# Four SBUF buffers in place of two for the relu of odd less even scores

**Profile.** One profiled execution on the slowest core, in us unless ns is written; L12 is line 12 of the kernel. 1 busy time (PEld: TensorE's weight loads), 2 busy tenths in 40 slices (PEclk: granted clock), 3 DMA queues, 4 the chain that ended last, 5 costly groups with the idle time before them and its releaser, 6 DMA issues. The chain is left out here.

```text
span 988.1 us, 22363 instructions; the slowest of 8 cores (974.6 to 988.1 us)
## 1 busy us (share of the span) xinstructions
PE 843.6 (85%) x8460; PEld 351.8 (36%) x8460; DVE 710.5 (72%) x1698; ACT 641.3 (65%) x817; POOL 462.4 (47%) x538
## 2 busy tenths in 40 slices
PE   2984799999999999999986684869998999998862
PEld 1552333333333333333223542323343434332441
DVE  5746877887887888888555958497777788871297
ACT  1445689999998999999882233325556565667411
POOL 7246758787877787876782101380111122122100
PEclk9997789999999999999997776657889999998776
DMA  7399593484836363530504204314217212302021
GB/s 174 57 221 247 123 158 66 104 132 100 140 89 108 78 98 80 87 88 6 144 3 145 79 1 107 85 17 123 42 17 155 55 32 28 55 15 61 14 88 43
DMA packets 70650, 85.63 MB, mean 87 GB/s; under 512 B 22914, under 2 KB 43442, under 8 KB 70319
## 3 DMA queue, kind: packets, MB, share of 16 engines
q1 hardware_dynamic: 66383, 80.54, 39.0%
q10 hardware_dynamic: 3664, 3.41, 1.2%
q0 software_dynamic: 496, 0.26, 0.1%
HBM read 60.82 MB, written 22.09 MB: 84 GB/s over the span
## 5 line engine op out<-in xcount | busy, mean ns | idle before, releaser
L1382 POOL TENSOR_TENSOR Anear<-Agates,tabs 128x484 f32<-128x484 f32 (+2 forms) x256 | 240.1, 941 | 86.4 <-DVE Asc L1548 84.1
L1455 ACT ACTIVATE Aprob<-Asc 128x1024 f32<-128x1024 f32 x256 | 261.5, 1022 | 8.3 <-DVE Asc L1548 6.9
L1548 DVE TENSOR_TENSOR Asc<-Asc,Anear 128x484 f32<-128x484 f32 (+2 forms) x256 | 156.3, 611 | 87.6 <-PE Asc L1613 86.4
L1455 ACT ACTIVATE Cprob<-Csc 128x1024 f32<-128x1024 f32 (+4 forms) x176 | 150.4, 872 | 91.0 <-PE Csc L1605 90.7
L1746 PE MATMUL Aop<-Aprob,values 128*17 128x256 f32 (+2 forms) x2048 | 158.8, 385 | 4.5 <-issue 1.4
L1486 DVE CUSTOM_DVE_ANT_0 Aabove<-Amp,Aabove 128x512 f32<-128x512 f32 x230 | 157.2, 684 | 4.4 <-ACT Aabove L1432 2.1
L1432 ACT ACTIVATE Aabove<-Amp 128x512 f32<-128x512 f32 x230 | 137.8, 599 | 32.0 <-PE Amp L1622 13.1
L1351 POOL TENSOR_SCALAR_AFFINE_SELECT Cprob<-Cprob 128x512 f32<-128x512 f32 x64 | 40.6, 634 | 212.0 <-ACT Cprob L1455 211.9
L1498 DVE TENSOR_REDUCE Cmx<-Cmp 128x1 f32<-128x512 f32 (+2 forms) x164 | 108.1, 686 | 32.3 <-PE Cmp L1703 17.0
L1613 PE MATMUL Asc<-AQA,AKA 115*128 115x512 bf16 (+9 forms) x440 | 97.5, 325 | 4.5 <-ACT Aprob L1455 4.5
L1746 PE MATMUL Cop<-Cprob,next_v 128*17 128x128 f32 (+1 forms) x1728 | 97.4, 325 | 1.4 <-POOL Cprob L1351 1.1
(11 more groups left out here) (276 smaller groups left out, 1232.2 us busy)
## 6 DMA issues: line engine op xcount, KB each, us to landing
Agates<-gate SPq DMA_DIRECT2D x16, 1024.0 KB, 6.8
AQA<-q SPq DMA_DIRECT2D x35, 128.0 KB
o<-group_out SPq DMA_DIRECT2D x64, 64.0 KB, 2.1
item<-o SPq DMA_DIRECT2D x4, 1024.0 KB, 5.0
tabs<-skew SPq DMA_DIRECT2D x32, 121.0 KB, 5.7
AKA<-k SPq DMA_DIRECT2D x30, 128.0 KB
CQA<-q SPq DMA_DIRECT2D x30, 128.0 KB
q<-parts SPq DMA_DIRECT2D x4, 768.0 KB, 4.7
```

The costliest lines, as they stand in the source:

```text
L1382: pool.tensor_tensor(near[:, u % 2, 0:hi - lo], gates[:, g, lo:hi], tabs[:, hg * G + g, place], ALU.mult).then_inc(s_prod, 1)
L1455: act.activation(prob[:, j % 2, heads[0]:heads[-1] + 1, lo:], score_view(u, heads, lo), ACT.Exp).then_inc(s_exp, 1)
L1548: vec.tensor_tensor(sc[:, u % 2, lo:hi], sc[:, u % 2, lo:hi], near[:, u % 2, 0:hi - lo], ALU.add).then_inc(s_near, 1)
```

**Old kernel.**

- time, median of 3 runs: 990.07 us (987.46 to 1003.65)
- span of the profiled execution, slowest core (5): 988.1 us
- core 1: span, mean granted TensorE clock: 974.6 us, 0.915
- core 5: span, mean granted TensorE clock: 988.1 us, 0.889
- TensorE busy: 843.6 us (85%)
- VectorE busy: 710.5 us (72%)
- ScalarE busy: 641.3 us (65%)
- GpSimd busy: 462.4 us (47%)
- relu, ScalarE line 1432, 128x512: first at 93.7 us
- maximum, VectorE line 1486, 128x512: 94.5 to 474.9 us

**Reference program.**

```python
x = x + attn_a(layernorm(x))     # 16 heads of 16, 1024 tokens, gated relative-position bias
x = x + ffn(layernorm(x))        # int8-quantised product
x = x + attn_b(layernorm(x))     # causal
x = x + ffn(layernorm(x))

def attn_a(h):
    q, k, v = split_heads(h @ Wq.T + bq), split_heads(h @ Wk.T + bk), split_heads(h @ Wv.T + bv)
    gate = gate_a * (gate_b * gru_const - 1.0) + 2.0
    scores = q @ k.T / sqrt(16) + gate * pos_bias
    return softmax(scores) @ v @ Wo.T + bo
```

**Change tried.**

`above` has four buffers in place of two, and unit u uses buffer u % 4. The relu of unit u waits for the maximum of unit u - 4 in place of u - 2. TensorE's wait for a count of `s_max` that its start value does not yet exceed is left out (it had stood for two units of group 0).

```diff
+ABOVE = 4
...
-            above = sb("above", [P, 2, N // 2], F32)
+            above = sb("above", [P, ABOVE, N // 2], F32)
...
                 def odd_above(n, u):
                     act.wait_ge(s_diff, MU * n + u + 1)
-                    act.wait_ge(s_max, MAX_0 + MU * n + u - 1)
-                    act.activation(above[:, u % 2], pair_banks(n, u)[1], ACT.Relu).then_inc(s_above, 1)
+                    act.wait_ge(s_max, MAX_0 + max(0, MU * n + u - ABOVE + 1))
+                    act.activation(above[:, u % ABOVE], pair_banks(n, u)[1], ACT.Relu).then_inc(s_above, 1)
...
-                        vec.tensor_tensor_reduce(out=above[:, u % 2], in0=pair_banks(n, u)[0], in1=above[:, u % 2],
+                        vec.tensor_tensor_reduce(out=above[:, u % ABOVE], in0=pair_banks(n, u)[0], in1=above[:, u % ABOVE],
...
-                    if done_before(n, u) > -MAX_0:
+                    if done_before(n, u) > 0:
                         pe.wait_ge(s_max, MAX_0 + done_before(n, u))
```

More of the change, by code:

```diff
@@ L1021, in attend @@
         SU, MU = len(todo_s), len(todo_m)
-        assert MU % 2 == 0 and SU % 2 == 0
+        assert MU % 2 == 0 and SU % 2 == 0 and (causal or MU % ABOVE == 0)
         through = [sum(u[0] <= j for u in todo_s) for j in range(NT)]
```

**Predicted.** The prediction took TensorE to limit the opening's gain at the lower clock: 2.8 us from 9 pairs at full clock plus perhaps 0.3 us elsewhere, about 3 us off the kernel before, giving 987.0 us, range 982 to 992.5.

**After the run.** With four buffers the kernel takes 985.49 us (median of 20 runs) against 990.15 us for the kernel before (median of 20): 4.66 us less. Runs in which the cores of a die had a clearly lower granted clock are left out of the ratios and kept in the medians. The profiled execution has a span of 980.3 us on its slowest core, now core 4.

The account below looks back on a forecast made before the run.

Parts of the forecast that it names:

- The cause: Before the main loop, relu and maximum alternate through two SBUF buffers: two units cost 1.54 us, against 1.23 us at VectorE's pace.
- The bound of 4.9 us: Most the four buffers could gain in the whole kernel: 0.31 us off each of 16 pairs of first-group units.
- TensorE as the limit: In the opening at granted clock 0.56, TensorE is busy all 3.00 us for four units, so nearly nothing can be gained.
- the 14 us at the full clock: Part of the 25 us opening, holding about 9 pairs at 0.31 us each: 2.8 us gained.
- the 11 us at the lower level: Part of the 25 us opening where TensorE limits: perhaps 0.3 us gained.
- the term of about 3 us: Gain expected in the opening: 2.8 us at the full clock and perhaps 0.3 us from the rest.
- The main loop starts that much earlier: Maxima, their transposition and the shift's transfers follow in a chain, so the opening's gain of about 3 us moves the loop up.
- the later groups gain nothing: From the second group on, one PSUM pair is used and the relu's old wait is already met; ScalarE waits for TensorE alone, 4.0 us.
- The way to a slower kernel: Denser opening lowers the granted clock; 0.01 lost on the slowest core costs 5 us, ending near 992 us; over 2% slower: chance 0.01.

**Why the prediction was right in the outcome and wrong in some of its terms.**

**The cause was named rightly.** The prediction said that relu and maximum take turns through two SBUF buffers while the 32 maxima of the first group are made ahead of the main loop, at 1.54 us for two units, and that VectorE's own pace would be 1.23 us. That is the cause of the measured outcome: from the first relu to the last maximum the opening went from 25.52 to 20.59 us (medians of eight cores), 4.93 us, and with the first group's old wait put back, all else left changed, it is 25.49 us and the kernel takes 0.9995 (0.9977 to 1.0012) of the time before. The bound of 4.9 us (16 pairs at 0.31 us are 4.96) was met in full. The change as a whole gave 0.9956 (0.9939 to 0.9974), 4.66 us of 990.15, with 987.0 us forecast and 985.49 us measured.

**TensorE as the limit was wrong.** The prediction gave the 14 us at the full clock their 2.8 us and the 11 us at the lower level nearly nothing, since TensorE was busy 3.00 of 3.00 us there "for the same four units". The units were VectorE's four; TensorE did 53 matmuls in that stretch and 32 in the one before, since it was making up for 0.96 us in which it had stood still. Its units started 0.61 and 0.62 us apart there at a granted clock of 0.50, against the 0.77 us a unit of the two buffers. After the change they start 0.63 us apart on core 5 at 0.50, and VectorE is busy 2.80 of 2.80 us with its maxima 0.61 us apart. So the lower level held TensorE near its limit, but the limit lay at VectorE's pace, and the term of about 3 us should have been 4.9. The Trainium skill's page "Perfetto Trace Analysis", section "Identifying the Most-Contended Engine", says that a matmul's busy share is no good measure of how close TensorE is to its limit, because matmuls are pipelined. This case's traces agree: it was busy 3.00 of 3.00 us both where VectorE did four units (before) and where it did nearly five (after).

**"The main loop starts that much earlier" was half right.** The chain did move up, but three terms were left out, and they partly cancel. The split of the maxima into parts became 0.92 us shorter. The first units of the second group gained 0.35 us. And VectorE now waits for the selector tables on six of eight cores, 1.2 to 4.1 us, which it did on none before the change, so that the stretch to the first exponential grew by 1.36 us in all. With the two casts moved behind the next maxima that stretch fell from 8.10 to 6.05 us, and the kernel took 0.9934 (0.9909 to 0.9958) of the time before. -4.93, -0.92 and +1.36 make -4.5 us: the forecast of 3 us was nearer than its reasoning, by luck, since one term was too small by 1.9 us, another of 0.92 us was missing, and so was the wait, which went the other way.

**That the later groups gain nothing was right for the main loop, and missed 0.35 us ahead of it.** VectorE's idle time before its maxima in the main loop is 0.3 us before and after, and still 0.3 us when the longer distance is kept for the first group alone; that kernel took 0.9971 (0.9952 to 0.999). There TensorE writes the next differences only after the previous maximum, so the relu's wait is already met. But the first units of the second group use two pairs of PSUM banks, not one as the prediction had it, and there the old wait did hold a relu back: its fourth maximum came 0.89 us after the third before the change, 0.61 us with it, and 0.89 us again with the longer distance in the first group alone.

**The way to a slower kernel did not come.** It was that the denser opening lets the granted clock fall. The slowest core's mean granted clock in the profiled executions was 0.889 before and 0.905 after. These are single executions, and no run here ties the clock to the change.

**What to carry to other kernels.**

Where two engines hand buffers to each other, add one buffer's round (here 0.60 + 0.69 + about 0.25 us = 1.54 us) and divide it by the number of buffers: two give 0.77 us a unit, three give 0.51 us, below VectorE's 0.61 us, so three already free it; with three buffers the opening took 20.55 us. Do not take a busy TensorE for one at its limit at the pace you see: measure how far apart its units start (here 0.61 to 0.63 us at 1.2 GHz), see whether it was catching up, and ask whether the engine behind it was kept waiting. And when a stretch gets shorter, look in the orders of the engines just behind it for a wait on a transfer that it had hidden, above all one for data that is needed much later.

**What the runs showed of the hardware.**

A small VectorE operation took over three times as long (0.65 against 0.19 us) while GpSimd was working. Before the change, core 5, VectorE splits the maxima (timeline):

```profile
119.26 0.19 DVE L1167 TENSOR_TENSOR Amneg<-Azeros,Amx 128x32 f32<-128x32 f32 x1
119.49 0.93 DVE L1169 TENSOR_TENSOR Amparts<-Amneg,Azeros 128x32 bf16<-128x32 f32 x1
120.45 0.65 DVE L1171 TENSOR_TENSOR Amrest<-Amneg,Amparts 128x32 f32<-128x32 f32 x1
121.14 0.65 DVE L1175 TENSOR_TENSOR Amparts<-Amrest,Azeros 128x32 bf16<-128x32 f32 x1
121.82 0.19 DVE L1177 TENSOR_TENSOR Amparts<-Amrest,Amparts 128x32 bf16<-128x32 f32 x1
```

while GpSimd on the same core does:

```profile
119.31 1.07 POOL L1361 TENSOR_TENSOR item<-Aident_half,gall 128x512 bf16<-128x512 f32 x1 [2.01 <-DVE Amx L1486]
120.33 1.41 POOL L1382 TENSOR_TENSOR Anear<-Agates,tabs 128x306 f32<-128x306 f32 x2
```

The 0.93 us operation ends at 120.42, just behind GpSimd's first, which ends at 120.38; the last of the 0.65 us ones ends at 121.79, behind 121.74; and the one after it, with GpSimd idle, takes 0.19 us. After the change, on core 4, GpSimd's last multiplication ends at 119.91, its near products have not begun, and the same steps read:

```profile
119.03 0.93 DVE L1170 TENSOR_TENSOR Amparts<-Amneg,Azeros 128x32 bf16<-128x32 f32 x1
119.99 0.19 DVE L1172 TENSOR_TENSOR Amrest<-Amneg,Amparts 128x32 f32<-128x32 f32 x1
120.22 0.19 DVE L1176 TENSOR_TENSOR Amparts<-Amrest,Azeros 128x32 bf16<-128x32 f32 x1
```

The stretch became shorter by twice the difference of 0.65 and 0.19 us, that is 0.92 us. The Trainium skill's page "SBUF — State Buffer", section "Who interferes with whom", says that a VectorE instruction with two inputs in SBUF contends with a GpSimd instruction that reads SBUF, and that the ports they share are locked by one at a time. The traces agree: the ends of the slow operations follow GpSimd's ends by about 0.05 us. No run here varied it by itself.

TensorE stood still once in the opening on many cores, ahead of the same matmul (from `first_keys`, 57x167, into `Amp`), with nothing in the profile that it waited for. Before the change two of eight cores show it, 0.41 and 0.96 us; after the change seven, 0.31 to 2.20 us; with the longer distance in the first group alone four, 1.96 to 3.04 us; with the casts moved six, 0.31 to 3.32 us; with three buffers one, 0.59 us, and with the old wait put back one, 0.69 us. After the change VectorE lost time by it on two cores alone, 1.22 us by the 2.20 us of core 5 and 0.42 us by the 1.41 us of core 6; the four PSUM pairs and the relus already done covered the rest. What stops TensorE is not shown.

```profile
103.57 0.69 DVE L1487 CUSTOM_DVE_ANT_0 Aabove<-Amp,Aabove 128x512 f32<-128x512 f32 x1 [1.22 <-PE Amp L1623]
```
